# The last batch of three edge loops with 14 steps in place of 16

### What is the reference?

```python
# attention layer, twice (heads=4, ch=64; heads=1, ch=256)
h = (x @ W).reshape(n, heads, ch)
e = leaky_relu(es[src] + ed[dst], 0.2)
m = segment_max(e, dst)
w = exp(e - m[dst])
out = segment_sum(h[src] * (w / segment_sum(w, dst)[dst])[:, :, None], dst)
# relation layer
score = h[src] @ w_src + h[dst] @ w_dst + rel_emb[etype] @ w_rel
alpha = exp(leaky_relu(score)); alpha = alpha / sum(alpha, axis=1)   # one entry per edge
agg = segment_sum((h[src] + rel_emb[etype]) @ weight_neighbor * alpha, dst)
out = relu(agg) + loop_message
```

### Which lines change?

In the last batch of each loop only LAST = 830 - 816 = 14 steps are run. The last two gathers, weighings or relation one-hots, destination one-hots, matmuls and additions of each loop are left out; the counts that are waited for follow. What is made for a batch as a whole (scores, maxima, exponents, weights) is still made for 16 steps.

```diff
--- before.py
+++ after.py
@@ -57,6 +57,7 @@
 assert NODE_TURNS * NODE_U == NB and EFULL == ROWS - 1 and ROWS * TPR >= TILES
 assert STEPS % (4 * U) == 0 and TURNS % RB == 0
 CHAIN = U + 1
+LAST = TILES + NB - 1 - (TURNS - 1) * U
 EARLY = 12
 SPLIT = 3 * NODE_U
 FILL = (24, 31, 34)
@@ -810,6 +811,11 @@
 def number(b):
 
     return b[0] * RB + b[1]
+
+
+def steps_in(b):
+
+    return LAST if isinstance(b[0], int) and b == (TURNS // RB - 1, RB - 1) else U
 
 
 def batches(eng, body):
@@ -896,7 +902,7 @@
 
         def filled(b):
 
-            return 16 * U * (b[0] + 1)
+            return 16 * (U * (b[0] + 1) - U + steps_in(b))
 
         def slots(b, lo=0, n=U):
 
@@ -936,7 +942,7 @@
                     if not exists(b):
                         return
                     j = number(b)
-                    for u in range(U):
+                    for u in range(steps_in(b)):
                         if u == 0:
                             pool.wait_ge(s_idx, j + 1)
                         after(pool, s_mm, (j - RB) * U + u + 1)
@@ -1030,7 +1036,7 @@
                                 rel_away(m, 1)
                             if u == 11:
                                 rel_hot(m, 1)
-                        if not exists(b):
+                        if not exists(b) or u >= steps_in(b):
                             continue
                         j, slot = number(b), r * U + u
                         act.wait_ge(s_w, j + 1)
@@ -1168,7 +1174,8 @@
                         blocks = blocks_of(k, mybir.EngineType.DVE, number(b), behind=LEAD)
                     for u in range(U):
                         if exists(b):
-                            prepare(b, u)
+                            if u < steps_in(b):
+                                prepare(b, u)
                             if u == 0:
                                 less_one(b)
                             if u == LEAD:
@@ -1193,7 +1200,7 @@
                     relation.vector(dve, link)
                 batches(dve, body)
                 blocks = blocks_of(k, mybir.EngineType.DVE, STEPS // LEAD, n=LEAD, behind=LEAD)
-                for u in range(LEAD):
+                for u in range(LEAD - U + LAST):
                     add((TURNS // RB - 1, RB - 1), U - LEAD + u, blocks[u])
 
             @block.tensor
@@ -1656,6 +1663,11 @@
 ONE_HOT = D + 1
 ONES = ONE_HOT + REL
 RW_COLS = ONES + 1
+
+
+def steps_of(i):
+
+    return LAST if isinstance(i, int) and i == TURNS - 1 else U
 
 
 def relation_layer(k, ctx):
@@ -1749,7 +1761,7 @@
             @block.gpsimd
             def _(pool):
                 def body(i):
-                    for u in range(U):
+                    for u in range(steps_of(i)):
                         n = i * U + u
                         if u % H == 0:
                             pool.wait_ge(s_idx, 2 * i + u // H + 1)
@@ -1770,6 +1782,11 @@
                 def body(i):
                     for u in range(U):
                         n = i * U + u
+                        if u >= steps_of(i):
+                            if u == U - 1:
+                                act.wait_ge(s_score, 4 * TURNS)
+                                nc.scalar.activation(part[:, 3, :], part[:, 3, :], ACT.Exp).then_inc(s_exp, 1)
+                            continue
 
                         after(act, s_mm, n - U + 1)
                         settled(act, k.passed)
@@ -1839,7 +1856,7 @@
                 def score_sum(i, g):
 
                     us = slice(g * QS, (g + 1) * QS)
-                    for u in range(g * QS, (g + 1) * QS):
+                    for u in range(g * QS, min((g + 1) * QS, steps_of(i))):
                         dve.wait_ge(s_row[u], 16 * (i + 1))
                     dve.wait_ge(s_rest, i + 1)
                     nc.vector.tensor_tensor(part[:, g, :], rows[:, us, D], rest[:, us], ALU.add).then_inc(s_sum, 1)
@@ -1885,7 +1902,8 @@
 
                         following = (i, u // QS + 1) if u + QS < U else (i + 1, 0)
                         more = u + QS < U or not (isinstance(i, int) and i == TURNS - 1)
-                        prepare(u)
+                        if u < steps_of(i):
+                            prepare(u)
                         if not (isinstance(i, int) and i == TURNS - 1):
                             if u == 2:
                                 dst_hot(i + 1)
@@ -1912,7 +1930,7 @@
                             leaky(*following)
                         if u % QS == 2 and more:
                             inverse(*following)
-                    for u in range(U - LAG, U):
+                    for u in range(U - LAG, steps_of(i)):
                         add(u, blocks[u])
                 turns(dve, TURNS, body)
 
```

### Where does the old version spend its time?

One profiled execution on the slowest core, in us unless ns is written; L12 is line 12 of the kernel. 1 busy time (PEld: TensorE's weight loads), 2 busy tenths in 40 slices (PEclk: granted clock), 3 DMA queues, 4 the chain that ended last, 5 costly groups with the idle time before them and its releaser, 6 DMA issues. The chain is left out here.

```text
span 3710.9 us, 79026 instructions
## 1 busy us (share of the span) xinstructions
PE 2753.2 (74%) x12202; PEld 1690.9 (46%) x12203; DVE 2707.6 (73%) x9198; ACT 2733.9 (74%) x7769; POOL 2415.8 (65%) x2523
## 2 busy tenths in 40 slices
PE   7476777777677548787777877667888888888888
PEld 5344444444444335454554554463333334443357
DVE  4577777777777946666676676677888888888875
ACT  3488787878878468988998898757666666666643
POOL 1577777777775057777777777407777777777730
PEclk9678777777777766767777777758999999999999
DMA  4544444444442245555555555345444454444442
GB/s 137 165 132 135 131 136 131 134 135 130 136 130 84 69 138 162 152 161 162 151 162 152 161 162 151 113 135 153 139 144 141 141 146 139 144 139 144 139 135 70
DMA packets 235363, 512.08 MB, mean 138 GB/s; under 512 B 65041, under 2 KB 127583, under 8 KB 235164
## 3 DMA queue, kind: packets, MB, share of 16 engines
q0 software_dynamic: 120240, 331.07, 31.9%
q1 hardware_dynamic: 111260, 175.43, 14.7%
q10 hardware_dynamic: 3664, 3.67, 0.4%
HBM read 476.02 MB, written 33.95 MB: 137 GB/s over the span
## 5 line engine op out<-in xcount | busy, mean ns | idle before, releaser
L944 POOL DMA_INDIRECT ring<-h_rows,idx x1664 | 1597.1, 960 | 722.7 <-issue 362.2
L1264 PE MATMUL sum<-ring,hot 128*128 128x264 f32 (+1 forms) x3328 | 1372.2, 539 | 43.2 <-ACT ring L1039 12.4
L1039 ACT ACTIVATE ring<-ring 128x64 f32<-128x64 f32 (+1 forms) x4160 | 1187.6, 364 | 1.2 <-issue 1.2
L1088 DVE TENSOR_TENSOR acc<-acc,sum 128x264 f32 (+1 forms) x1664 | 703.7, 423 | 476.3 <-PE sum L1264 451.4
L1758 POOL DMA_INDIRECT rows<-x_rows,idx x832 | 805.3, 968 | 361.0 <-issue 206.0
L1978 PE MATMUL sum<-rows,hot 128*128 128x458 f32 x1664 | 795.6, 590 | 170.0 <-DVE hot L1873 161.2
L1264 PEld LDWEIGHTS sum<-ring,hot 128*128 128x128 f32 x3328 | 734.8, 252 | 219.3 <-issue 65.5
L1066 DVE TENSOR_SCALAR hot<-iota_row,dst_step 128x128 f32<-128x128 f32 x1664 | 501.6, 302 | 101.0 <-PE sum L1264 82.5
L1882 DVE TENSOR_TENSOR acc<-acc,sum 128x458 f32 x832 | 522.8, 628 | 50.0 <-DVE acc L1882 21.6
L1978 PEld LDWEIGHTS sum<-rows,hot 128*128 128x128 f32 x1664 | 283.2, 194 | 418.6 <-DVE hot L1873 200.9
L1776 ACT ACTIVATE distance<-iota_row,et_step 128x200 f32<-128x200 f32 x832 | 374.7, 450 | 27.3 <-issue 15.1
(11 more groups left out here) (289 smaller groups left out, 3238.8 us busy)
## 6 DMA issues: line engine op xcount, KB each, us to landing
dlow<-dst_local_by_step SPq DMA_DIRECT2D x156, 512.0 KB
ring<-h_rows,idx POOLq DMA_INDIRECT x1664
elow<-relation_by_step SPq DMA_DIRECT2D x52, 512.0 KB
rows<-x_rows,idx POOLq DMA_INDIRECT x832, 2.8
x_rows<-xin SPq DMA_DIRECT2D x52, 128.5 KB, 2.4
x_block<-x_rows SPq DMA_DIRECT2D x52, 128.0 KB
x_and_loop_rows<-x_and_loop SPq DMA_DIRECT2D x52, 128.0 KB
h_rows<-hout SPq DMA_DIRECT2D x49, 130.0 KB, 2.0
```

Of the source, the lines that this page charges most:

```text
L944: pool.indirect_dma_start(out=ring[:, r * U + u, 0:D + C], out_offset=None, in_=rows_d, in_offset=bass.IndirectOffsetOnAxis(ap=idx[:, r * ...
L1039: last = nc.scalar.activation(ring[:, slot, o], ring[:, slot, o], ACT.Copy, scale=ring[:, slot, D + c:D + c + 1])
L1088: v.tensor_tensor(o, o, ps[u % 4][:, 0:W], ALU.add).then_inc(s_acc, 1)
L1264: nc.tensor.matmul(ps[u % 4][:, 0:W], hot[:, u, :], ring[:, r * U + u, :], start=True, stop=True).then_inc(s_mm, 1)
```

### How fast was the old version?

| | |
|---|---|
| time, median of 3 (lowest to highest) | 3714.77 us (3713.61 to 3716.41) |
| profiled execution, its own time | 3712.78 us |
| its span in the profile | 3710.9 us, 79026 instructions |
| mean granted TensorE clock | 0.815 |
| PE busy | 2753.2 us (74%) |
| DVE busy | 2707.6 us (73%) |
| ACT busy | 2733.9 us (74%) |
| POOL busy | 2415.8 us (65%) |
| gathers of both attention loops, L944, x1664 | 1597.1 us, 960 ns each |
| gathers of the relation loop, L1758, x832 | 805.3 us, 968 ns each |

### Did it help?

Change in run time: -0.28%.

| | before | after |
|---|---|---|
| time, median (lowest to highest) | 3715.31 us (3711.82 to 3719.6) | 3706.25 us (3698.85 to 3709.06) |
| ratio, 95% interval | | 0.9972 (0.9962 to 0.9982) |
| span of the profiled execution | 3710.9 us | 3704.5 us |
| gathers of the attention loops and of the relation loop | x1664, x832 | x1660, x830 |

The kernel is 9 us faster by the medians; the interval of the ratio allows 7 to 14 us. The spans of the profiled pair differ by 6.4 us.

What follows compares the result with a forecast made beforehand. The prediction took each loop's end to be paced by its own steps, with no next batch to prepare. Steps and waits summed to 5.6 + 3.2 = 8.8 us, so 3714.8 - 8.8 = 3706 us, between 3700 and 3712.

Steps and rivals of the forecast that it cites:

- 5.6 us for two steps at the three loops' ends: Last batch of each loop: two steps fewer save 1.9, 1.3 and 2.4 us, 5.6 us in sum, all on the path.
- 3.2 us as three quarters of two waits on the last gathers: Second and third loops: shorter waits on the last gathers save 4.2 us at best, of which 3.2 us were counted.
- First loop, two steps at 0.96 us, 1.9 us: End of the first loop: ScalarE's four weighings pace each step at 0.96 us, so two steps are 1.9 us.
- Second loop, two steps at 0.63 us and three quarters of a wait of up to 2.6 us: Second loop's end: two steps save 1.3 us; ScalarE's 2.7 us wait shrinks by up to 2.6 us, three quarters counted.
- Third loop, 2.4 us for two steps and up to 1.6 us for a wait: Third loop's last batch: two steps save 2.4 us; VectorE's 1.58 us wait for the last gathers goes, three quarters counted.
- The store of the loop's last rows may close the third loop instead: Third loop's end: the last rows' store may close it instead, one reason to count 3.2 of 4.2 us.
- Moved code could make a loop slower, by 25 us: One of the first two loops: a 2.08 us issue stall in each of 12 turns, about 25 us; slower had 0.04.

### Why the prediction held, and where its parts were off

The forecast was 3706 us, 8.8 us less than before: 5.6 us for two steps at the three loops' ends, and 3.2 us as three quarters of two waits on the last gathers. Measured were 3706.25 us, 9.1 us less by the medians (7 to 14 by the ratio). The main cause is what it named: each of the three loops ends two steps earlier, and the last batch's chain in the second loop and its last score sum in the third begin without a wait on the last two gathers. In the two traces the three ends shrank by 1.9, 4.9 and 4.0 us. With semaphore increments in place of the instructions left out, so that the code behind lay where it had before, the change kept its gain (0.9978 of the time before, 0.9969 to 0.9988).

1. *First loop, two steps at 0.96 us, 1.9 us.* Right. From the last weights to the last addition every kernel with 16 steps took 17.93 us, those with 14 steps 16.02 or 16.03 us, those with 12 steps 14.12 us.

2. *Second loop, two steps at 0.63 us and three quarters of a wait of up to 2.6 us.* The cause was right and the sum too small: 3.2 us were counted. From the weights of batch 50, the last but one, to the end of the loop the kernel before took 37.69 us, the change 32.77 and 31.13 us in two traces and 31.47 us with its code padded back, 4.9 to 6.6 us less. With the two gathers alone left out it was 34.11 us. The term that was too small is the wait: nothing of it was given back by the chain behind it, and the chain itself was shorter. ScalarE's rows of the kernel before, at the beginning of that chain and at its end:

```profile
2373.47 0.23 ACT L983 ACTIVATE es_of_batch<-ring 128x16 f32<-128x16 f32 x1 [2.72 <-DMA ring<-h_rows,idx]
...
2387.22 0.23 ACT L989 ACTIVATE ring<-exponents 128x16 f32<-128x16 f32 x1 [1.35 <-DVE exponents L1151]
```

and those of the kernel after:

```profile
2372.80 0.21 ACT L989 ACTIVATE es_of_batch<-ring 128x16 f32<-128x16 f32 x1
...
2385.09 0.21 ACT L995 ACTIVATE ring<-exponents 128x16 f32<-128x16 f32 x1
```

Two waits went, 2.72 and 1.35 us, not one. What goes with the second is seen in the windows of the two kernels: from the weights of batch 50 to the copy that begins the chain, from there to the weights of the last batch, and from these to the last addition (start and end, length, busy time of PE, PEld, DVE, ACT and POOL, granted TensorE clock, DMA share, GB/s; PEld is TensorE's weight load). Before:

```profile
2365.05:2373.47 8.42, 4.73 (x37) 3.17 (x35) 4.42 (x16) 5.70 (x11) 4.24 (x5) 0.85 0.37 89
2373.47:2387.22 13.75, 12.17 (x53) 7.96 (x54) 8.79 (x39) 12.40 (x18) 0.00 (x0) 0.53 0.00 1
2387.22:2402.74 15.52, 13.22 (x67) 7.44 (x65) 12.89 (x42) 7.08 (x19) 0.00 (x0) 0.97 0.00 1
```

after:

```profile
2367.19:2372.80 5.61, 5.61 (x36) 4.01 (x35) 3.39 (x12) 5.61 (x11) 1.89 (x2) 0.50 0.30 76
2372.80:2385.09 12.29, 9.19 (x64) 6.38 (x64) 10.10 (x44) 12.29 (x18) 0.00 (x0) 0.92 0.00 1
2385.09:2399.96 14.87, 13.14 (x54) 8.40 (x54) 11.46 (x37) 6.28 (x18) 0.00 (x0) 0.79 0.00 1
```

So the 4.9 us are 2.81 us up to the copy, where the wait on the gather went whole, 1.46 us in the chain, and 0.65 us at the end, where two steps had been counted at 1.3 us. Before, TensorE stood still for 3.7 of 8.42 us while the gather was out, and the chain ran at a granted clock of 0.53, near the lower of its two levels (1.2 of 2.4 GHz). After, the chain had 0.92; its 12.29 us are then all ScalarE's own work (12.29 us busy). The other traces go the same way: the kernels that kept the two gathers there had 0.50 in the chain and took 14.10 us.

A chain's length goes with the clock, and a low clock doesn't need a late gather. Two earlier chains of the kernel before, of batch 41, which began without a wait, and of batch 48, for which ScalarE waited 1.73 us on the last gather:

```profile
2171.44:2185.50 14.06, 12.15 (x53) 7.71 (x54) 10.13 (x44) 12.38 (x19) 10.71 (x12) 0.55 0.59 175
2312.09:2325.02 12.93, 10.14 (x66) 6.86 (x67) 8.86 (x39) 12.40 (x17) 9.88 (x11) 0.84 0.57 162
```

Over batches 4 to 47 of this loop, in nine traces of the kernels here, the 53 chains at a clock of 0.50 took 14.7 us on average and the 64 at 0.85 or more 12.7 us, while the 143 without a wait on a gather and the 71 behind one of 1.5 to 2.3 us took 13.5 us alike. Only the five behind a longer wait, 2.31 to 3.12 us, all had 0.50, as the last batch had 0.50 to 0.53 behind its waits of 2.15 to 3.45 us. Whether so long a wait brings the low clock on stays open: no run held the clock fixed, and with the two steps left out but the gathers kept it was 0.50 already from the weights of batch 50 to the copy.

What two steps gave at this end goes with the clock too. In the trace of the kernel after it was 0.50 in the first 4.4 us behind the last batch's weights; in the second trace of the same kernel it was 1.00 there, and the end took 13.22 us, 2.3 us less than before:

```profile
2384.16:2397.38 13.22, 10.91 (x54) 6.15 (x52) 11.31 (x37) 6.28 (x18) 0.00 (x0) 1.00 0.00 1
```

The last gather's row in the kernel before starts at 2369.56 us and lasts 0.95 us, and ScalarE waits until 2373.47 us, 2.96 us beyond the row's end. The Trainium skill, page Perfetto Trace Analysis, section "DMA Instruction — SWDGE (GPSIMD)", says that such a row ends when the descriptors have been written and not when the data have moved; the trace agrees with it by these 2.96 us.

3. *Third loop, 2.4 us for two steps and up to 1.6 us for a wait.* Right in both: the last batch took 22.02 us before and 18.05 us after. Alone, the two gathers were worth 1.33 us and the two steps 2.10 us, less than their terms; in these two traces the stall of VectorE in the last batch, 2.08 us before, was 2.57 and 2.59 us long.

4. *The store of the loop's last rows may close the third loop instead.* Not in the traced pair, where the next stage's first load comes 1.0 us after the last addition; in the padded change it came 1.5 us after it and 2.5 us after the store's issue had ended. The change has about used up what this end could give: with four steps left out, and padded, the end and the stage behind it took 146.2 us together, and 145.2 to 145.9 us in three traces with two.

5. *Moved code could make a loop slower, by 25 us.* It did not for this change. A wait of VectorE on issue did come into its second loop's last turns, 2.63 and 2.77 us in two traces, with none there before or with the code padded back; yet from the first gather to the weights of batch 50 that loop took 1039.93 and 1040.33 us, and 1040.50 us before. A cost of this kind showed at a smaller size than forecast: with four steps left out the kernel gained only 4 us (0.9989, 0.9980 to 0.9999), and with the same steps out and the code padded back, 10 us (0.9972, 0.9961 to 0.9983); the two intervals overlap slightly. Part of the loss is a wait on issue of 5.17 us in the stage behind the third loop, in code that nobody had changed. Of 9 us that the second loop lost in that kernel, its trace shows 2.5 us on VectorE and 1.8 us on ScalarE as waits on issue in the last turns; where the rest went stays open.

That the median came within 0.3 us of the forecast is luck. The three ends gave 10.8 us in the two traces where 8.8 were forecast, and the spans also hold stretches without a change that vary by several us from one execution to the next (1056 to 1062 us for the first loop up to the weights of batch 50).

### What carries over to other kernels?

At the end of a long pipelined loop, price rounding twice: by the step spacing of the last batch, which nothing hides, and by the loads that the last batch waits for, since the gathers of padding steps come last and the chain waits for them too. When a second wait goes away together with a late load, look for the same wait in batches where nothing came late before calling it the load's price: here it went with TensorE's granted clock. When a gain of a few microseconds is below the spread of whole executions, compare the changed stretches, and pad the code back to its old places before calling a missing gain a property of the idea.

### What did the runs show of the hardware?

The wait on issue near the third loop's end goes with the place of VectorE's code. It lasted 2.08 us before the addition of step 9 in the kernel before, 2.44 us before that of step 12 after the change, whose code ahead of it is shorter by the steps left out in the first two loops, and 2.57 us before step 9 again when the third loop alone was changed, with the code ahead as it was. With four steps out the last batch had none and the next stage one of 5.17 us; once that kernel was padded it was 2.57 us before step 9. The Trainium skill, page Runtime: NRT & Kernel Launch, section "Instruction fetch mechanics", says that an engine's instructions are refilled in blocks of 16 KiB, with the cost of a block's edge mostly hidden; the dependence on the code's place fits with that, though the waits here, 2 to 5 us, stood in the open. That they are such refills was not shown.
